# Value order in the first routing, and the biases of the first experts added by a one-hot product

**Profile.** How to read it: one execution, slowest core, us unless ns; L and a number is a source line. 1 busy time by engine, 2 the same in 40 slices (tenths; PEclk the granted TensorE clock), 3 DMA queues, 4 the chain that set the end, 5 groups by cost and what they waited for, 6 DMA issues and landing times. The chain is left out here.

```text
span 949.3 us, 16493 instructions
## 1 busy us (share of the span) xinstructions
PE 802.9 (85%) x5838; PEld 702.4 (74%) x5838; DVE 586.6 (62%) x1417; ACT 468.1 (49%) x900; POOL 343.8 (36%) x353
## 2 busy tenths in 40 slices
PE   6798787689897999999815999999999616999995
PEld 3565565467376999999704899989899616999995
DVE  5874455433503555665524778889988468677772
ACT  0134343444205677776601555554555406788881
POOL 4793322300720111122254345375462430233334
PEclk9899899989958999999957899999999757999998
DMA  7597464500315988888471000000000134677763
GB/s 250 71 235 128 99 139 102 123 1 2 132 45 215 366 316 318 309 300 312 167 159 19 1 1 2 1 33 20 27 29 12 41 126 143 201 233 234 235 178 39
DMA packets 59776, 127.29 MB, mean 134 GB/s; under 512 B 13308, under 2 KB 46240, under 8 KB 49983
## 3 DMA queue, kind: packets, MB, share of 16 engines
q1 hardware_dynamic: 39214, 104.93, 32.5%
q0 software_dynamic: 20208, 20.21, 12.6%
q10 hardware_dynamic: 288, 1.31, 0.3%
HBM read 102.46 MB, written 25.80 MB: 135 GB/s over the span
## 5 line engine op out<-in xcount | busy, mean ns | idle before, releaser
L160 PE MATMUL PS<-w_high,e_hT_high 128*128 128x256 f32 x376 | 108.7, 289 | 1.0 <-issue 1.0
L160 PE MATMUL PS<-w_low,e_hT_high 128*128 128x256 f32 x376 | 105.9, 282 | 0.0
L160 PE MATMUL PS<-w_high,e_hT_low 128*128 128x256 f32 x376 | 105.8, 281 | 0.0
L2411 POOL DMA_INDIRECT out<-keyval,e_to x24 | 49.6, 2066 | 119.4 <-DVE keyval L2464 112.7
L1911 POOL TENSOR_TENSOR rn<-ss,half_neg 128x16 f32<-128x16 f32 x16 | 46.7, 2916 | 92.7 <-DVE ss L2023 92.7
L1113 POOL TENSOR_TENSOR e_seen<-half_neg 128x1 f32 (+1 forms) x23 | 13.9, 603 | 163.9 <-DVE e_y L1157 163.9
L160 PEld LDWEIGHTS PS<-w_high,e_hT_high 128*128 128x128 f32 x376 | 71.4, 190 | 1.3 <-issue 1.3
L160 PEld LDWEIGHTS PS<-w_low,e_hT_high 128*128 128x128 f32 x376 | 71.5, 190 | 0.0
L160 PEld LDWEIGHTS PS<-w_high,e_hT_low 128*128 128x128 f32 x376 | 71.4, 190 | 0.0
L566 PE MATMUL PS<-keys,q_high 128*128 128x308 f32 x128 | 50.5, 414 | 19.4 <-DVE peak L824 17.3
L2421 DVE TENSOR_TENSOR w_low<-w_sb,w_high 128x2048 fp32r<-128x2048 f32 x22 | 50.3, 2288 | 26.8 <-ACT w_high L2369 26.8
(11 more groups left out here) (319 smaller groups left out, 2401.8 us busy)
## 6 DMA issues: line engine op xcount, KB each, us to landing
w_sb<-in_e0w SPq DMA_DIRECT2D x24, 1024.0 KB, 7.2
w_sb<-in_e1w SPq DMA_DIRECT2D x23, 1024.0 KB, 5.3
e_w_other<-in_e0w SPq DMA_DIRECT2D x22, 1024.0 KB, 7.1
stack<-q_dram POOLq DMA_DIRECT2D x48, 128.0 KB, 5.3
slots<-zeros SPq DMA_DIRECT2D x6, 520.0 KB, 6.2
e_rows<-slots SPq DMA_DIRECT2D x12, 260.0 KB, 6.5
e_rows<-slots SPq DMA_DIRECT2D x23, 128.5 KB, 3.2
slots<-zeros SPq DMA_DIRECT2D x5, 514.0 KB, 6.6
```

Source lines behind the costliest of these rows:

```text
L160: ins = nc.tensor.matmul(out, left(a), right(b), start=first and n == 0, stop=last and n == 2)
L2411: nc.gpsimd.indirect_dma_start(out=k.out, out_offset=bass.IndirectOffsetOnAxis(ap=to[:, i, n:n + 1], axis=0), in_=y[:, i % Y_RING, n, :], ...
```

**Timings so far.**

| | us |
|---|---|
| time, median of 3 runs (lowest, highest) | 952.22 (950.69, 956.07) |
| the profiled execution: time, span | 951.08, 949.3 |
| TensorE busy over the span; mean granted clock | 802.9 (85%); 0.92 |
| values, pair and key-value products in the routing | 243.0 to 289.0 |
| ScalarE's last copy of the routing ends | 290.1 |
| first experts: first rows loaded, first transpose starts | 291.4, 293.5 |
| up products of tile 0 and of tile 1 | 5.69 and 3.81 |
| tile loop, 301 to 455: TensorE busy, granted clock, DMA share | 153.33 of 154, 1.00, 0.87 |
| bias product, TensorE, 46 records for 23 tiles: median | 0.426 |

**Computes.**

```python
# first experts
expert_id = argmax(x @ wr + br)
h = gelu(x @ w1[e] + b1[e]);  y = h @ w2[e] + b2[e]      # e = expert_id of the token
# second attention: no softmax, so keys and values can be multiplied first
kn = k / max(norm(k), 1e-12)                             # 16 heads of 64
attn = einsum('bhqd,bhkd->bhqk', qn, kn)
out  = einsum('bhqk,bhkd->bhqd', attn, v) @ wo
```

**Patch.** The values are made, kept and scaled in the order 2, 0, 1, and the roots on GpSimd in the order 0, 2, 1. Pair products wait for two value parts (batch 0) or three (batch 1). Three products that nothing reads are added at the end of the routing and four ahead of the first experts' first transpose. The second biases of all eight experts are loaded once and split into a high and a low part. For each tile the bias is added by two fp32r products of 8 rows with `hot`, which has ones in the row of the tile's expert; `hot` is made from `hot0`, which the routing computes. The load of a bias per tile is dropped.

```diff
@@ -937,10 +937,13 @@
         w1_ring = [k.w1_sb, sb("w1_other", [P, KC, F])]
         w2_ring = [k.w2_sb, sb("w2_other", [P, FC, D])]
         w2_parts = k.w2_parts
-        b1_sb, b2_sb = sb("b1_sb", [P, 2, FC]), sb("b2_sb", [1, 2, D])
+        b1_sb, b2_sb = sb("b1_sb", [P, 2, FC]), sb("b2_sb", [E0, D])
+        b2_parts = [sb(f"b2_{part}", [E0, D], F32R) for part in PARTS]
+        hot = sb("hot", [E0, 2, P], F32R)
         y = sb("y", [P, 2, D])
-        rows_in, b1_in, b2_in, stored = (
-            [sem(f"{name}{r}") for r in range(2)] for name in ("rows_in", "b1_in", "b2_in", "stored"))
+        rows_in, b1_in, stored = (
+            [sem(f"{name}{r}") for r in range(2)] for name in ("rows_in", "b1_in", "stored"))
+        b2_in, b2_high, b2_ready, hot_ready = sem("b2_in"), sem("b2_high"), sem("b2_ready"), sem("hot_ready")
         w1_in = [k.weights_in["e0"][0], sem("w1_other_in")]
         w2_in = [k.weights_in["e0"][1], sem("w2_other_in")]
         turned, numbered, xT_ready = sem("rows_turned"), sem("numbered"), sem("rowsT_ready")
@@ -980,12 +983,6 @@
                 def load_weights(ring, name, arrived, r, e):
                     sp.dma_start(ring[r][:, :, :], k.ap[name][bass.ds(e, 1), :, :, :]
                                  .rearrange("a p c f -> p (a c) f")).then_inc(arrived[r], 16)
-
-                def load_last_bias(i):
-                    j, r = i
-                    e = expert_of_tile(k, sp, 2 * j + r)
-                    at_least(sp, downed, after(i, 2))
-                    sp.dma_start(b2_sb[:, r, :], b2[bass.ds(e, 1), :]).then_inc(b2_in[r], 16)
 
                 def tile(i, n):
                     j, r = i
@@ -1001,13 +998,12 @@
                     at_least(sp, bent, HB * after(i, 2))
                     sp.dma_start(b1_sb[:, r, :], b1[bass.ds(e, 1), :, :].rearrange("a p f -> p (a f)"))\
                         .then_inc(b1_in[r], 16)
-                    if n != 0:
-                        load_last_bias(before(i))
+                    if n == 0:
+                        sp.dma_start(b2_sb[:, :], b2).then_inc(b2_in, 16)
                     if n == 2:
                         sp.dma_start(k.wq1[:, :, :], k.ap["wq1"]).then_inc(k.wq1_in, 16)
 
                 tiles_of(sp, tile)
-                load_last_bias(divmod(count - 1, 2))
                 sp.wait_ge(fixed_ready, 1)
                 sp.dma_start(mw2_raw, k.ap["mw2"]).then_inc(k.mw2_in, 16)
                 sp.wait_ge(upped, HB * count)
@@ -1047,9 +1043,12 @@
                     for f in range(FC):
                         product(nc, k.PS[:, BANK_Y + r, 0:D], lambda a: hT[a][:, r, f, :],
                                 lambda b: w2_parts[b][:, r, f, :], f == 0, False)
-                    pe.wait_ge(b2_in[r], 16 * (j + 1))
-                    nc.tensor.matmul(k.PS[:, BANK_Y + r, 0:D], k.small["ones"][0:1, :], b2_sb[:, r, :],
-                                     start=False, stop=True).then_inc(downed, 1)
+                    pe.wait_ge(b2_ready, 1)
+                    pe.wait_ge(hot_ready, after(i))
+                    for part in range(2):
+                        last = nc.tensor.matmul(k.PS[:, BANK_Y + r, 0:D], hot[:, r, :], b2_parts[part][:, :],
+                                                start=False, stop=part == 1)
+                    last.then_inc(downed, 1)
 
                 def tile(i, n):
                     up(i, n)
@@ -1058,6 +1057,9 @@
                     if n != 0:
                         down(before(i))
 
+                for _ in range(4):
+                    nc.tensor.matmul(k.PS[:, 7, :], k.ident,
+                                     k.keyval1[:, 1, 0:2, :].rearrange("p c d -> p (c d)"), start=True, stop=True)
                 turn((0, 0))
                 tiles_of(pe, tile)
                 down(divmod(count - 1, 2))
@@ -1100,6 +1102,8 @@
                         high_fixed(0)
 
                 high_w2((0, 0))
+                act.wait_ge(b2_in, 16)
+                nc.scalar.activation(b2_parts[0][:, :], b2_sb[:, :], ACT.Copy).then_inc(b2_high, 1)
                 tiles_of(act, tile)
                 act.wait_ge(downed, count - 1)
                 nc.scalar.activation(k.kv1_parts[0][0], k.keyval1[:, 0, :, :], ACT.Copy).then_inc(fixed_high, 1)
@@ -1141,6 +1145,9 @@
                         .then_inc(xT_ready, 1)
                     nc.vector.tensor_copy(numbers[:, bass.ds(2 * j + r, 1)],
                                           rows[:, r:r + 1, D]).then_inc(numbered, 1)
+                    at_least(dve, downed, after(i, 2))
+                    nc.vector.tensor_copy(hot[:, r, :], k.hot0[0:E0, bass.ds(2 * j + r, 1)]
+                                          .to_broadcast((E0, P))).then_inc(hot_ready, 1)
 
                 def low_h(i, q):
                     r = i[1]
@@ -1175,6 +1182,8 @@
 
                 keep_x((0, 0))
                 low_w2((0, 0))
+                dve.wait_ge(b2_high, 1)
+                low(b2_parts[1][:, :], b2_sb[:, :], b2_parts[0][:, :]).then_inc(b2_ready, 1)
                 tiles_of(dve, tile)
                 keep_y(divmod(count - 1, 2))
                 dve.wait_ge(fixed_high, 2)
@@ -1278,7 +1287,8 @@
         pairs_made, pairs_ready, keyvals_made, keyvals_kept = (sem(n) for n in (
             "pairs_made", "pairs_ready", "keyvals_made", "keyvals_kept"))
         RANKS, COUNTS = TILES * E0, 2 * TILES * E0
-        KEY_BANKS, VALUE_BANKS, PAIR_BANKS, KEYVAL_BANKS = (4, 6, 4), (6, 4, 6), (0, 1, 2, 3), (4, 6)
+        KEY_BANKS, VALUE_BANKS, PAIR_BANKS, KEYVAL_BANKS = (4, 6, 4), (4, 6, 6), (0, 1, 2, 3), (4, 6)
+        VALUE_ORDER = (2, 0, 1)
         PAIRS_AT_ONCE = 4
         GROUPS1 = BATCH * IC // PAIRS_AT_ONCE
         experts_known = sem("experts_known")
@@ -1307,16 +1317,16 @@
                     project(n, k.wk1, KEY_BANKS[n]).then_inc(keys_made, 1)
 
                 def values(n):
-                    pe.wait_ge(keys_kept, min(n + 2, 3))
-                    if n == 2:
+                    pe.wait_ge(keys_kept, 2 if n == 2 else 3)
+                    if n == 1:
                         pe.wait_ge(values_kept, 1)
                     project(n, k.wv1, VALUE_BANKS[n]).then_inc(values_made, 1)
 
                 def pair_products(g):
                     b = g * PAIRS_AT_ONCE // IC
                     tail = slice(32 * b, 32 * b + TAIL)
+                    pe.wait_ge(values_ready, 2 + b)
                     if g == 0:
-                        pe.wait_ge(values_ready, 3)
                         pe.wait_ge(keys_kept, 3)
                     for m in range(PAIRS_AT_ONCE):
                         i = (g * PAIRS_AT_ONCE + m) % IC
@@ -1349,13 +1359,16 @@
                 nc.tensor.matmul(k.PS[:, BANK_RANK, COUNTS:COUNTS + E0], k.small["ones"], upto[:, TILES, :],
                                  start=True, stop=True).then_inc(ranked, 1)
                 keys(2)
-                for n in range(3):
+                for n in VALUE_ORDER:
                     values(n)
                 pair_products(0)
                 for g in range(GROUPS1):
                     if g + 1 < GROUPS1:
                         pair_products(g + 1)
                     keyval_products(g)
+                for _ in range(3):
+                    nc.tensor.matmul(k.PS[:, PAIR_BANKS[0], :], k.ident,
+                                     k.wo1[:, 0:2, :].rearrange("p c d -> p (c d)"), start=True, stop=True)
 
             @block.scalar
             def _(act):
@@ -1368,7 +1381,7 @@
 
                 def keep_values(n):
                     rows = KEY_PARTS[n][1]
-                    act.wait_ge(values_made, n + 1)
+                    act.wait_ge(values_made, VALUE_ORDER.index(n) + 1)
                     nc.scalar.activation(
                         vn[0:rows, n, :],
                         k.PS[0:rows, VALUE_BANKS[n]:VALUE_BANKS[n] + 2, :].rearrange("p b f -> p (b f)"),
@@ -1399,7 +1412,7 @@
 
                 def root_keys(n):
                     rows = KEY_PARTS[n][1]
-                    pool.wait_ge(keys_summed, n + 1)
+                    pool.wait_ge(keys_summed, 3 if n else 1)
                     nc.gpsimd.tensor_tensor(norms[0:rows, n, :], norms[0:rows, n, :],
                                             k.half_pos[0:rows, 0:H1], ALU.pow).then_inc(keys_rooted, 1)
 
@@ -1411,10 +1424,10 @@
                     nc.gpsimd.indirect_dma_start(
                         out=k.slots0, out_offset=bass.IndirectOffsetOnAxis(ap=k.slot0[:, t:t + 1], axis=0),
                         in_=k.rows_out[:, t, 0:D + 1], in_offset=None).then_inc(scattered, 16)
-                    if t == 2:
+                    if t == 1:
+                        root_keys(2)
+                    if t == 3:
                         root_keys(1)
-                    if t == 4:
-                        root_keys(2)
                 pool.wait_ge(scattered, 16 * TILES)
 
             @block.vector
@@ -1431,11 +1444,11 @@
                 def scale_values(n):
                     rows = KEY_PARTS[n][1]
```

(14 more changed lines are left out.)

**Outcome.** The edit saved 1.3% of the run time.

The changed kernel takes 940.55 us (median of 3 runs, 939.43 to 940.74), before 952.22 (950.69 to 956.07): the ratio is 0.9866, with a 95% interval of 0.9819 to 0.9914. It is faster by 11.7 us, half of the 22.5 that were forecast, and the time lies above the forecast range of 922 to 938 us. The profiled execution has a span of 938.9 us (before 949.3) and a mean granted clock of 0.927 (before 0.920).

A forecast was written before the change was run, and what follows sets the result against it. TensorE was taken to set the pace in the routing and be busy throughout the tile loop. Savings of 13.8 + 1.2 + 7.5 = 22.5 us, against 952 before, gave 929.7 us, range 922 to 938.

The forecast's parts named there:

- Closing the gap: Routing, before the first pair product: TensorE's 4.40 us idle goes, as the needed value parts are ready in time.
- The clock: Routing's pair and key-value products: granted clock stays at 1.00, so they take 19.8 instead of 30.9 us, 11.1 saved.
- The filling products: Three at the routing's end lose 1.7 us; four at the first experts' start keep the clock up, about 1.2 won.
- The bias products: Tile loop, last down to next up product: two fp32r products at 0.12 us save some 0.38 x 23 = 8.7 us.
- the allowance for DMA: Tile loop: of the biases' 8.7 us only 7.5 are counted, since the DMA share is already 0.87.
- The wait of VectorE: Tile loop: the extra copy waits for the previous tile's down products, but what it holds up is wanted 3 us later.
- routing, start of the first experts and biases: The forecast's three summed savings: 13.8 us in the routing, 1.2 at the first experts' start, 7.5 in the tile loop.

**Why the prediction was wrong.**

**What made the kernel faster.** Mainly the new order of the values: with the order alone, and the biases as before, the kernel took 940.93 us, 9.8 less than the 950.71 of the kernel before beside it. In the profile of the changed kernel the routing is 7.1 us shorter: TensorE's wait before the first pair product is closed (4.6), the pair and key-value products take 26.9 instead of 30.9 us (4.0), and three filling products lengthen it by 1.5. The biases add 4.4 us in the profile: 4.0 in 21 tiles and 0.2 in each of the tiles at both ends. With the biases alone the kernel took 944.94 us against 951.11. The medians don't add up as the profiles do: the order alone is within 0.4 us of the whole change, so how much of the 11.7 us belongs to the biases is known from the profile and not from the times.

**Closing the gap: right.** The forecast was that the gap of 4.40 us goes, since the third and the first part of the values are ready before the last value product ends. The first pair product now starts with no idle time before it, 10.49 us after the first value product instead of 15.11.

**The clock: this step failed.** "The gap closes and the clock should stay at 1.00", for which 11.1 us were counted; 4.0 came. The clock of 0.51 in the old pair products was put down to the idle time ahead of them. But with no gap it fell as well: 4.9 us after the first pair product the granted clock was 0.51 (1.2 GHz) for 6.7 us. It then rose and fell twice more; these later changes came within 0.6 us of the end of a group of products, down after pair products and up after key-value products, save the last rise, within the last key-value products. In all, the clock was at half for some 13.6 of the 26.9 us. With the order alone, again with no gap, it was at half for 16.9 of 28.1 us, longer than in one of the two profiles with the old gap (15.1 of 27.5, in the kernel with the biases alone). Each pair product of 128 rows is followed by one of 26, and two records then take 0.42 us at full clock. With the products of 26 rows replaced by ones of 128 (which leaves out what the 26 rows contribute and counts the rest twice) two records took 0.22 us, the clock stayed at 1.00, and the stretch took 15.1 us instead of 26.9. Which property of these slower products lowers the clock, their pace or something that goes with it, is not shown. The profile before held the hint, late in its pair products, where the clock is at 1.00:

```profile
282.41 0.48 PE L1326 MATMUL PS<-kn,vn 26*128 26x128 f32 x2
282.83 0.49 PE L1325 MATMUL PS<-kn,vn 128*128 128x128 f32 x2
283.25 0.48 PE L1326 MATMUL PS<-kn,vn 26*128 26x128 f32 x2
```

Two records start every 0.42 us, 0.21 each, while the up products, with as many columns, need 0.12 (32 records in 3.81 us). The forecast's 0.206, from 34 records in 7.00 us, mixes these with key-value products of twice the columns, and it was not held against the pace of other products. TensorE counted as busy, and in the pair products nearly half of that was pause. The gap is not without blame: with the gap filled and nothing else changed, the old kernel took 4.4 us less (interval 0.2 to 6.6). That is also about what the clock gained here (4.0), and with the 4.6 of the closed gap it comes near the 9.8 of the order alone.

The Trainium skill, page TensorE: Matmul & The Clock Gate, section "A second HAM failure mode: psum-queue depth-cycling", tells of a kernel in which short pauses between groups of products made the clock swing between its two levels. The trace here agrees in that the clock swings between 0.50 and 1.00, here with TensorE busy throughout, though the pauses here come with the rows of the products and not between their groups.

**The filling products: right in size, and idle in effect.** A loss of 1.7 us at the end of the routing was forecast, and 1.50 measured; 1.2 us were to be won at the start of the first experts, and 1.1 were: the first bias product came 1.6 sooner after the routing, while the second tile lost 0.5 to rows that came late. Without these products the kernel took 939.87 us against 940.55.

**The bias products: the mechanism right, a term too large.** The forecast gave two fp32r products the down products' pace of 0.12 us, and so 0.38 us a tile (0.33 after the allowance for DMA). This term was mis-sized: the distances around and between the two products of 8 rows are 0.20 to 0.22, even from one of them to the other, so the tile became 0.20 us shorter: 7.49 to 7.29 us. That is 4.4 us instead of 7.5. The profile before showed such a distance too, 0.21 us from the last down product to the old bias product of one row (308.28 to 308.49). With zeros added up to 128 rows, the weights are loaded during the product before, the distances are 0.11 to 0.13, and a tile takes 6.90 us. That kernel took 930.90 us, which lies in the range that was forecast for the change; this is luck and confirms nothing, since its clock still fell (0.80 in the pair and key-value products).

The Trainium skill, page TensorEngine Tiling (Array Packing), section "Key Properties", says that a change of the tiling mode drains TensorE. The trace fits it at the two borders between 128 and 8 rows (0.21 and 0.20 us where 128-row products need 0.11), if the products of 8 rows run in another mode, which no run here shows; between the two products of 8 rows, where nothing changes, there are 0.22 us as well, so a change of mode can't be all of it.

**The wait of VectorE: right.** The copy that makes `hot` waits for the down products of the tile before, 33.7 us in all, and it costs nothing. Two of the waits of the changed kernel between 290 and 450 us (engine and line, who was waited for, total, times, longest):

```profile
DVE e_hot L1149 <- PE PS L1049: 33.7, 21, 1.8
ACT w_high L1073 <- PE PS L1049: 30.8, 19, 1.7
```

TensorE itself waits for two things in all that time, 1.1 and 0.3 us, both in the first tiles. DMA didn't bind either in the long run: 331 GB/s at a share of 0.88, where it was 324 at 0.87; with bias products of 128 rows the share was 0.89.

The sum of routing, start of the first experts and biases: forecast 13.8 + 1.2 + 7.5 = 22.5; in the profiles 7.1 + 1.1 + 4.4 = 12.6, of which 2.2 are hidden in the spans by stretches that the change doesn't touch. The clock's term made up 7.1 of the missing 9.9, the pace of the bias products 3.1; the other terms together came out 0.3 better than forecast.

**What to carry to other kernels.**

Before giving a stretch of TensorE back its full clock in a forecast, compare its pace at full clock with that of products of the same size elsewhere: if it is slower with no idle time on record, the cause of the low clock may lie in the products, and closing the gap ahead of them gives back only a part. Padding a product of few rows with zeros to 128 rows can make it faster when it stands in a stream of products of 128 rows, as it did for the bias products of 8 rows; for the pair products of 26 rows this was not tried. And a stretch in which the clock swings is not worth a single profile's duration: compare several executions.

**What was not expected of the hardware.**

- Products of few rows among products of 128 took longer from start to start. Bias products of 8 rows in fp32r took 0.20 to 0.22 us, and padded to 128 rows 0.11 to 0.13; pair products in fp32 with 26 rows by turns took 0.42 us for two records, and with 128 rows 0.22. Where the rows change from 128 to 8 or back, the weights are not loaded ahead (at 374.09 for the product at 374.10, and at 374.52 for the next up product); padded, their load begins 0.11 us before the product.
- The granted clock fell to half with TensorE busy throughout: 4.9 us after the first pair product in the changed kernel, 3.8 with the order alone, 6.4 with the old gap filled. After the gap of 4.40 us the clock stayed at half for 15 us in one execution and for 24 in another; with no gap, and the order alone, for 17.
- The kernel before scatters by 10 us over 17 runs (946.42 to 956.68). The three runs of the changed kernel lie within 1.3 us, but the three runs of the kernel before beside them lie within 5.4, so three runs say little about the scatter.
